# VectorE normalizes pair i+2 before it reads the products of pair i, in three norm-and-product stages

## What was changed

VectorE's work is taken out of the common body. The same instructions, with the same waits, are now in two functions, `normalize` and `read`. VectorE normalizes pairs 0 and 1 first; then, for i = 0 to 5, it normalizes pair i+2 and reads pair i; then it reads pairs 6 and 7. The other engines keep their order.

```diff
-                def run(i, u, ahead, now):
-                    if ahead:
-                        k, w = i + 1, 1 - u
-                        if later(k, 2):
-                            dve.wait_ge(x_done, k - 1)
-                            if rows_out is not None:
-                                dve.wait_ge(out_stored[w], 8 * (k - w))
-                        for g in range(G):
-                            last = nc.vector.tensor_scalar(xn[:, w, g, :], row(X, G * k + g), col(mean, G * k + g), col(rstd, G * k + g),
-                                                           ALU.subtract, ALU.mult)
-                        last.then_inc(xn_ready, 1)
-                    if now:
...
-                body(dve, run)
+                def normalize(k, w, first=False):
+                    if not first:
+                        dve.wait_ge(x_done, k - 1)
+                        if rows_out is not None:
+                            dve.wait_ge(out_stored[w], 8 * (k - w))
+                    for g in range(G):
+                        last = nc.vector.tensor_scalar(xn[:, w, g, :], row(X, G * k + g), col(mean, G * k + g), col(rstd, G * k + g),
+                                                       ALU.subtract, ALU.mult)
+                    last.then_inc(xn_ready, 1)
+
+                def read(i, u):
+                    if XT is not None:
+                        dve.wait_ge(x_copied, i + 1)
+                        nc.vector.tensor_copy(XT[:, :, bass.ds(G * i, G), :].rearrange("p k g s -> p g k s"), xs[:, u, :, :, :])\
+                          .then_inc(kept, 1)
+                    dve.wait_ge(l_done, i + 1)
...
+                normalize(0, 0, first=True)
+                normalize(1, 1, first=True)
+                with dve.Fori(0, STEPS // 2 - 1) as j:
+                    for u in range(2):
+                        normalize(2 * j + 2 + u, u)
+                        read(2 * j + u, u)
+                read(STEPS - 2, 0)
+                read(STEPS - 1, 1)
```

More of the change, by code:

```diff
@@ new lines, in read @@
+                def read(i, u):
[4 more added lines that the diff above has]
+                    dve.wait_ge(l_done, i + 1)
+                    products = PS[:, 2 + u, 0:G * N].rearrange("p (g n) -> p g n", g=G)
+                    if small_bias is None:
+                        nc.vector.tensor_copy(batches(logits, i), products).then_inc(l_read, 1)
+                    else:
+                        nc.vector.tensor_tensor(batches(logits, i), products, small_bias[:, :].unsqueeze(1).to_broadcast([P, G, N]),
+                                                ALU.add).then_inc(l_read, 1)
+                    if base is not None:
+                        dve.wait_ge(b_done, i + 1)
+                        dve.wait_ge(bias_added, i + 1)
+                        nc.vector.tensor_tensor(batches(X, i), batches(X, i), PS[:, 4 + u, :].rearrange("p (g d) -> p g d", g=G), ALU.add)\
+                          .then_inc(b_added, 1)
```

## What the kernel has to compute

```python
# L0_ffn: mixture of 8 experts, top 2
x = _layernorm(x, axis=-1)
logits = jnp.einsum('th,eh->te', x, router_w)                 # 256 -> 8
...
# L2_ffn: base product and routed low-rank product
result = jnp.einsum('bsd,od->bso', x, base_w) + base_b        # 256 -> 256
logits = jnp.einsum('bsd,ed->bse', x, router_w) + router_b    # 256 -> 8
mid = jnp.einsum('bsd,dr->bsr', x, lora_A)                    # 256 -> 8
...
# L3_ffn: mixture of 32 experts, top 4
scores = jax.nn.softmax((xf @ gw + gb).astype(jnp.float32), axis=-1)   # 256 -> 32
```

## Where the time went without the edit

| what | value |
|---|---|
| time, median of 3 | 1696.18 us (1687.78 to 1696.44) |
| profiled execution, its time | 1691.36 us |
| its span | 1689.6 us |
| PE busy | 1217.6 us, 72% of the span |
| DVE busy | 1000.8 us, 59% |
| ACT busy | 703.0 us, 42% |
| POOL busy | 653.5 us, 39% |
| first stage (mixture of 8 experts) | about 160 to 190 us after the span's start |
| middle stage (base and low-rank product) | about 978 to 1029 us |
| third stage (mixture of 32 experts) | about 1227 to 1257 us |

### Its profile

How to read it: one execution, slowest core, us unless ns; L and a number is a source line. 1 busy time by engine, 2 the same in 40 slices (tenths; PEclk the granted TensorE clock), 3 DMA queues, 4 the chain that set the end, 5 groups by cost and what they waited for, 6 DMA issues and landing times. The chain is left out here.

```text
span 1689.6 us, 32001 instructions
## 1 busy us (share of the span) xinstructions
PE 1217.6 (72%) x8040; PEld 856.1 (51%) x8041; DVE 1000.8 (59%) x2404; ACT 703.0 (42%) x1377; POOL 653.5 (39%) x832
## 2 busy tenths in 40 slices
PE   2995459998848859957599867499551489898820
PEld 1664337675525524336477555377440257676610
DVE  4894433324759953995388624488548645555444
ACT  2883123432338854755188611388410013333200
POOL 2782032213637710310177510377300016555376
PEclk9997569998869979968799956599855599889855
DMA  4332032213611110021111000334310004435443
GB/s 129 114 117 92 32 100 66 62 56 100 184 34 38 35 57 0 0 69 38 33 38 37 13 12 1 119 135 147 144 51 0 19 15 130 124 117 129 98 125 109
DMA packets 108087, 123.32 MB, mean 73 GB/s; under 512 B 19331, under 2 KB 94956, under 8 KB 106604
## 3 DMA queue, kind: packets, MB, share of 16 engines
q1 hardware_dynamic: 96588, 85.71, 16.1%
q0 software_dynamic: 11136, 30.42, 7.0%
q10 hardware_dynamic: 288, 6.29, 0.9%
HBM read 89.85 MB, written 32.51 MB: 72 GB/s over the span
## 5 line engine op out<-in xcount | busy, mean ns | idle before, releaser
L349 POOL TENSOR_TENSOR a_t<-a_t,a_mx 128x512 f32<-128x512 f32 x256 | 267.2, 1050 | 121.7 <-DVE a_mx L367 115.1
L361 DVE TENSOR_TENSOR a_t<-a_ps,a_bias 128x512 f32<-128x512 f32 x256 | 169.5, 683 | 51.2 <-PE a_ps L493 47.3
L1372 PE MATMUL f_re_ps<-f_w_in,f_re_xT 128*128 x544 | 189.3, 473 | 0.0
L509 PE MATMUL a_ps<-ident,a_p 128*128 128x128 f32 x1024 | 169.7, 289 | 22.5 <-ACT a_p L445 12.3
L437 ACT ACTIVATE a_pT<-a_ps 128x512 f32<-128x512 f32 x256 | 152.7, 597 | 47.4 <-PE a_ps L509 46.8
L445 ACT ACTIVATE a_p<-a_t 128x512 f32<-128x512 f32 x256 | 160.3, 628 | 27.2 <-POOL a_t L349 26.5
L367 DVE TENSOR_REDUCE a_mx<-a_t 128x4 f32<-128x512 f32 x256 | 170.2, 676 | 0.0
L509 PEld LDWEIGHTS a_ps<-ident,a_p 128*128 128x128 f32 x1024 | 109.6, 143 | 87.3 <-issue 73.9
L1255 POOL DMA_INDIRECT f_re_xg<-f_rows_in,f_re_index x136 | 131.4, 966 | 57.8 <-issue 57.7
L1306 DVE TENSOR_TENSOR f_re_hin<-f_re_ps,f_bias 128x256 f32<-128x256 f32 (+1 forms) x136 | 68.5, 503 | 122.8 <-PE f_re_ps L1372 117.8
L1381 PE MATMUL f_re_ps<-f_w_out,f_re_hT 128*128 x512 | 136.3, 387 | 0.0
(11 more groups left out here) (305 smaller groups left out, 2283.8 us busy)
## 6 DMA issues: line engine op xcount, KB each, us to landing
f_rows_out<-f_re_y SPq DMA_DIRECT2D x136, 128.0 KB, 1.7
f_w_out<-in_L_w SPq DMA_DIRECT2D x16, 512.0 KB, 5.5
f_w_in<-in_L_w SPq DMA_DIRECT2D x8, 1024.0 KB, 5.2
a_kM<-in_ctxT SPq DMA_DIRECT2D x256, 16.0 KB, 1.7
a_vraw<-in_ctx SPq DMA_DIRECT2D x32, 128.0 KB, 2.1
f_w_in<-in_L_w SPq DMA_DIRECT2D x8, 512.0 KB, 4.0
f_rows_in<-f_np_xn SPq DMA_DIRECT2D x16, 256.0 KB, 2.1
a_kM<-a_KT SPq DMA_DIRECT2D x256, 16.0 KB, 1.7
```

The costliest lines, as they stand in the source:

```text
L349: nc.gpsimd.tensor_tensor(tc_, tc_, mx[:, c, :].unsqueeze(2).to_broadcast([P, T4, P]), ALU.subtract)\
L361: nc.vector.tensor_tensor(t_sb[:, c, :].rearrange("p (t s) -> p t s", t=T4), ps_s[:, c, :].rearrange("p (t s) -> p t s", t=T4), b.unsqueez ...
L509: last = nc.tensor.transpose(ps_t[turned_in(u, c)][:, t * P:(t + 1) * P], p_sb[:, c, t * P:(t + 1) * P], ident[:, :])
L1372: last = nc.tensor.matmul(PS[:, 2 + u, 0:FG], xT[:, u, d, :], w_in[:, one(expert(1)), d, :].rearrange("p o n -> p (o n)"), start=(d == 0), ...
```

## Measured

The edit saved 2.4% of the run time.

The changed kernel takes 1651.99 us (1650.5 to 1654.99), against 1692.8 us for the kernel before in the same comparison (1687.78 to 1696.44). The ratio is 0.9763, with a 95% interval of 0.9728 to 0.9798: 2.4% faster, clear of noise. The profiled execution's span fell from 1689.6 to 1648.8 us, by 40.8 us.

The account below looks back on a forecast made before the run. TensorE sets the pace in all three stages, held up by VectorE once a step. Closed gaps of 25 us less 3 given back take about 1693 to 1671 us; 4 us of clock gives 1667, range 1653 to 1682.

Parts of the forecast that it names:

- the gaps: TensorE's waits for VectorE's normalization: six per stage (pairs 2 to 7), 1.37 us outer, 1.43 us middle, together 25 us saved.
- The clock's term: Without gaps, parts of the first and third stages may run at the full clock, a step taking half: 4 us saved.
- 3 us given back: TensorE's own loop turns, so far hidden in the gaps, cost 3 us, estimated from VectorE's 0.37 us of issue.
- 2.84 us to hide 1.3 us of work behind: In the loop, normalization of i+3 hides behind transposes of i+2 and products of i+1: 2.84 us against about 1.3 needed.
- 8.2 less one for each that was forecast: First and third stage: six gaps of 1.37 us each go, less a share of the 3 us for loop turns.
- a warrant for the outer stages: The middle stage's clock rose to 0.99 after denser work, so the first and third might also speed up, 4 us.

## Afterwards

### Why the prediction was right on the gaps and wrong on the clock

The prediction was 1667 us with a range of 1653 to 1682; the time is 1651.99 us, 1 us below the range. The direction and the closing of the gaps held. The clock's term was put in the wrong stages and far too small.

**The main cause.** Three stages bring 8 pairs of tiles through TensorE: the outer two (first and third) transpose them and form products of 8 or 32 columns, and the middle one forms wide products of 256 columns besides. VectorE used to read the products of pair i before it normalized pair i+2, and TensorE stood idle for 0.9 to 1.7 us in each step until that was done. With the order turned back in otherwise unchanged new code the kernel took 1690.09 us, a ratio to the kernel before of 0.9996 (0.9974 to 1.0019); with the new order 1651.99. Of the 40.8 us that the span lost, 38.8 lie in the three stages:

| part | forecast | measured |
|---|---|---|
| TensorE's idle time in the three stages | 25 us less | 24.2 us less |
| TensorE's busy time in the outer stages | 3 us given back, 4 us gained by the clock | 2.1 us less, by overlap |
| TensorE's busy time in the middle stage | nothing | 12.5 us less |

The 2.0 us left lie outside the stages: 1.9 less between the first and the middle one, 1.9 more between the middle and the third, 1.9 less after the third and 0.1 less before the first. What moved there was not looked into.

**The gaps, right.** Six gaps per stage were to go, together 25 us, and they all went but for one of 0.29 us: in the third stage VectorE had to wait for the store of pair 0 before it could normalize pair 2. Timeline of the changed kernel:

```profile
1200.23 0.73 DVE L626 TENSOR_SCALAR f_np_xn<-X,f_r_mean,f_r_rstd 128x256 f32 x2 [2.63 <-DMA f_rows_in<-f_np_xn]
...
1201.02 1.11 PE L692 MATMUL f_np_ps<-ident,f_np_xn 128*128 128x128 f32 x4 [0.29 <-DVE f_np_xn L626]
```

The room was smaller than forecast. The prediction gave VectorE 2.84 us to hide 1.3 us of work behind. In a step of the first stage the products of one pair end at 166.87 and the next weight load needs the new tile at 168.96, which is 2.09 us, and VectorE is done after 1.63.

**The 3 us given back, wrong.** The prediction charged TensorE's own loop turns with 3 us, taken from VectorE's 0.37 us of issue at its loop's edge. TensorE shows no such idle time. On the contrary, its groups overlap. Transposes of 1.12 us and products of 1.72 us filled 2.63 us before the change and not 2.84, as the products began 0.21 us before the transposes were done. Without a wait the next transposes also begin 0.14 us before the products are done, and a step takes 2.45 us. So the outer stages gave 8.8 and 8.6 us, against 8.2 less one for each that was forecast. A busy time per group is not what the group adds to a stream that does not stop.

**The clock, the step that failed.** The prediction counted 4 us for it, in the first and third stage, and nothing in the middle one. It was the other way round. In the outer stages the granted clock is 0.50 (1.2 GHz) before and after. In the middle one it rose from 0.66 to 0.87 over the stage, and PE's busy time fell by 12.5 us, from 40.60 to 28.10. The experiments show each half:

- With the old order, so with the wait for VectorE in every step, but with five extra transposes per pair, whose result nobody reads, in the middle stage's gap, the kernel took 1680.62 us, 9.5 us less than without them, and the stage 41.8 us instead of 51.8. TensorE's idle time per step was 1.00 us instead of 1.54, and once the clock had risen it stayed at full speed (0.94 and then 1.00). So TensorE's idle time is what cost the clock in this stage.
- With the new order in the middle stage alone the stage took 30.2 us, as in the changed kernel, though it began 8.3 us later. So its short length does not hang on that moment.
- In the outer stages of the changed kernel TensorE is busy for 20.10 of 21.11 us and stays at 0.50. Four more transposes per pair left it there (26.92 us busy of 27.80, clock 0.50); four ordinary products of 256 columns per pair took it to 1.00 within 10 us. So the stage's place and the stores beside it did not hold the clock down. Which property of the added products raised it stays open, and so does why transposes helped to keep the full clock in the middle stage and did not raise it in the outer ones.

The sign was in the trace of before. The middle stage already swung between 0.50 and full speed there. The prediction used that as a warrant for the outer stages, which have no wide products, and did not price the middle stage, which has them, at its full-clock step of 3.1 us.

In the middle stage of the changed kernel the clock rose before the first pair's base products were done (3.54 us, against 3.76 at the low clock) and stayed up. The Trainium skill, in "TensorE: Matmul & The Clock Gate", Part 1, puts the mechanism so: "the default state is throttled, and activity releases the throttle." The middle stage agrees. In the outer stages TensorE was busy by the profile for 20.10 of 21.11 us and the clock stayed at 0.50; there the measurement decides. The Trainium skill's same page, in "Loop structure matters more than you think", marks VectorE's copy of a result out of PSUM as no break of TensorE's warmth in a loop whose next products follow at once. The runs here agree: in the new order the read goes on beside TensorE's work and the clock holds at 1.00, in the old one the next transposes waited 1.43 to 1.54 us behind the read and the normalization, and the clock fell back, to 0.66 over the stage.

### What to carry to other kernels

When the consumer of one step's result is also the producer of a later step's input, let it produce first, as far ahead as its buffers allow; here the two existing buffers were enough. Price a closed gap on TensorE in two ways: the gap, and the stage's own work at the full clock if the trace shows that the clock swings there. Ask what TensorE does in a stage before you count on its clock: here dense transposes and narrow products left it at half.

### What the runs showed of the hardware

- Work of no use can pay: five idle transposes per step (0.71 us at the full clock) in a gap of 1.54 us made a stage of 51.8 us one of 41.8 us.
- The full clock was lost again and again in a stage with a gap of 1.54 us in each step, and was kept where five transposes cut the gap to 1.00 us (steps of 4.82 us), in the same stage with the same products at the same distance of 2.04 us. Other gaps were not tried.
- In a stream without waits TensorE's groups overlap at both joints, by 0.21 and 0.14 us in the first stage, and a step of 1.09 and 1.71 us takes 2.45.
- Where a stage swings between the two clocks, its swings fall differently from kernel to kernel without changing its length much: the first rise came some 24 us into the middle stage of the kernel before, and within 9 us with the order turned back, and both took 51 to 52 us.
- Times may spread less once the swings are gone: the changed kernel's four runs lie within 4.5 us (1650.5 to 1654.99), the four of the kernel before in the same comparison within 8.7 (1687.78 to 1696.44). Four runs each are few, and that the swings cause the spread is not shown.
